# First routed block, position products, expert gates, and the first means of two norms, in a fused four-layer kernel

### Which function is being tuned?

```python
# x: (32, 32, 16, 16); x and t are residual streams, fp32
x = x + linear_attention_conv(_gn(x), ...)                  # L0
x = x + peripheral_conv(_gn(x), ...)                        # L1
t = _to_tokens(x)
t = t + L2_attn_ref(_ln_t(t), ...)                          # four layers, eight heads
t = t + L2_ffn_ref(_ln_t(t), ...)                           # mixture of experts
t = t + L3_attn_ref(_ln_t(t), ...)                          # squared attention and positions
t = t + L3_ffn_ref(_ln_t(t), ...)                           # routed blocks

def _ln_t(v, eps=1e-05):
    m = jnp.mean(v, axis=-1, keepdims=True)
    s = jnp.var(v, axis=-1, keepdims=True)
    return (v - m) / jnp.sqrt(s + eps)

def L2_ffn_ref(x, router_w, router_b, expert_w, expert_b):  # E = 8 experts, K = 2
    router_probs = softmax(x @ router_w + router_b)
    top_p, top_i = jax.lax.top_k(router_probs, K)
    top_p = top_p / jnp.sum(top_p, axis=-1, keepdims=True)
    expert_out = einsum('bnd,edc->bnec', x, expert_w) + expert_b
    gathered = take_along_axis(expert_out, top_i[..., None], axis=2)
    return einsum('bnk,bnkc->bnc', top_p, gathered)

# in L3_attn_ref: the position part beside the scores
    pos_attn = jnp.einsum('nm,bmd->bnd', rel, v)
    scores = where(causal, (q k / sqrt(hd)) ** 2, 0);  self_attn = silu(scores) @ v

# in L3_ffn_ref: a scan over 33 blocks, each of which takes its op from the first token
    op = jnp.argmax(h[0, 0, :NOPS])
    h = jnp.where(p['am'][op], attention(h), h)
    h = jnp.where(p['fm'][op], relu(h @ w1 + b1) @ w2 + b2, h)
```

### What does the change do?

Five places change.

The norm takes a number of chunks whose means are already made. The first mean of the norm before the experts is made at the end of the stage before it, and the first two means of the norm before the squared attention at the end of the expert stage, in banks 2 and 3.

In the choice of experts, the scaling of the gates and the first bf16 part become one product written as fp32, whose upper bf16 halves are read as the first part; three casts fall away. The copies of z are made in two halves of the columns, 32 transfers of 128 KB.

The position products of a group are made in the last two steps of the group before it, one product in each, in place of both at the group's first step.

In the routed blocks, TensorE's first block takes the same form of branches as the later ones. Two warming products come before the reading of the state, three after it. VectorE makes the first choice after scaling the second chunk instead of the first.

```diff
...
 MEAN_BANK = (0, 1, 4, 5)
+LN3_BANK = (2, 3, 4, 5)
 VAR_BANK = (6, 7)
...
-def token_norm(m, sem, name, parts, outs, eps, mean_w, gamma=None, ready=None):
+def mean_product(pe, m, bank, mean_w, part, k, first=True, final=True):
+    return pe.matmul(m.ps[:, bank, :], mean_w[:, :], part[:, k * CH:(k + 1) * CH], start=first, stop=final)
+def token_norm(m, sem, name, parts, outs, eps, mean_w, gamma=None, ready=None, banks=MEAN_BANK, begun=0, means=None):
...
     n = len(parts)
-    mean_ready = sem(name + "_mean_ready")
+    mean_ready = means or sem(name + "_mean_ready")
     centred = sem(name + "_centred")
...
     def run_pe(pe):
-        for k in range(NCH):
+        for k in range(begun, NCH):
             if ready:
...
             for i in range(n):
-                mm = pe.matmul(ps[:, MEAN_BANK[k], :], mean_w[:, :], ch(parts[i], k), start=(i == 0), stop=(i == n - 1))
+                mm = mean_product(pe, m, banks[k], mean_w, parts[i], k, i == 0, i == n - 1)
             mm.then_inc(mean_ready, 1)
...
             for i in range(n):
-                dve.tensor_tensor(ch(outs[i], k), ch(parts[i], k), ps[:, MEAN_BANK[k], :], ALU.subtract).then_inc(centred, 1)
+                dve.tensor_tensor(ch(outs[i], k), ch(parts[i], k), ps[:, banks[k], :], ALU.subtract).then_inc(centred, 1)
         for half in range(2):
...
                                   ALU.mult).then_inc(scaled, 1)
-            if first and k == 0:
+            if first and k == BANKS_FREE - 1:
                 first()
...
                 mm.then_inc(out_ready, 1)
+            pe.wait_ge(added, 1)
+            mean_product(pe, m, MEAN_BANK[0], m.blkmean, m.x, 0).then_inc(m.ln2_means, 1)
...
     parts_made = sem("me_parts_made")
-    repeated = sem("me_repeated")
+    repeated = [sem(f"me_repeated_{half}") for half in range(2)]
     gt_ready = sem("me_gt_ready")
...
-    norm = token_norm(m, sem, "ln2", [m.x], [m.z], EPS_T, m.blkmean)
+    norm = token_norm(m, sem, "ln2", [m.x], [m.z], EPS_T, m.blkmean, begun=1, means=m.ln2_means)
...
-                pe.wait_ge(parts_made, 3 * half + 4)
+                pe.wait_ge(parts_made, 2 * half + 3)
                 for t in range(8 * half, 8 * half + 8):
                     mm = pe.transpose(turned_gates(half)[:, t % 8 * 128:(t % 8 + 1) * 128],
-                                      m.gparts[:, t, :, :].rearrange("p a e -> p (a e)"), m.identb[:, :])
+                                      m.gupper[:, t, :, :, 1].rearrange("p a e -> p (a e)"), m.identb[:, :])
                 mm.then_inc(gt_ready, 1)
...
                                   start=(i == 0), stop=False)
+                if q == NW // J - 1:
+                    pe.wait_ge(added, 1)
+                    mean_product(pe, m, LN3_BANK[0], m.blkmean, m.x, 0).then_inc(m.ln3_means, 1)
                 pe.wait_ge(gated, J * (q + 1))
...
                 mm.then_inc(out_ready, 1)
+            pe.wait_ge(added, 2)
+            mean_product(pe, m, LN3_BANK[1], m.blkmean, m.x, 1).then_inc(m.ln3_means, 1)
...
-            sp.wait_ge(norm.done, NCH)
-            for j in range(J):
-                for e in range(4):
-                    sp.dma_start(m.zrep[32 * e:32 * e + 32, j, :], z[32 * j:32 * j + 32, :]).then_inc(repeated, 16)
+            for half in range(2):
+                part = slice(half * COLS // 2, (half + 1) * COLS // 2)
+                sp.wait_ge(norm.done, NCH // 2 * (half + 1))
+                for j in range(J):
+                    for e in range(4):
+                        sp.dma_start(m.zrep[32 * e:32 * e + 32, j, part], z[32 * j:32 * j + 32, part])\
+                            .then_inc(repeated[half], 16)
...
                 step(dve.reciprocal(share, place))
-                step(dve.tensor_tensor(sel, sel, over(share), ALU.mult))
                 tiles = slice(8 * half, 8 * half + 8)
-                g4 = m.sel2[:, :].rearrange("p (t e) -> p t e", t=G * S)[:, tiles]
-                r4 = m.key[:, :].rearrange("p (t e) -> p t e", t=G * S)[:, tiles]
-                dve.tensor_copy(m.gparts[:, tiles, 0, :], g4).then_inc(parts_made, 1)
-                dve.wait_ge(parts_made, 3 * half + 2)
-                step(dve.tensor_tensor(r4, g4, m.gparts[:, tiles, 0, :], ALU.subtract))
-                dve.tensor_copy(m.gparts[:, tiles, 1, :], r4).then_inc(parts_made, 1)
-                dve.wait_ge(parts_made, 3 * half + 3)
-                step(dve.tensor_tensor(r4, r4, m.gparts[:, tiles, 1, :], ALU.subtract))
-                dve.tensor_copy(m.gparts[:, tiles, 2, :], r4).then_inc(parts_made, 1)
+                step(dve.tensor_tensor(m.gparts[:, tiles, 0, :].rearrange("p t (j e) -> p t j e", j=J),
+                                       sel.rearrange("p (t j) e -> p t j e", j=J),
+                                       share.rearrange("p (t j) -> p t j", j=J).unsqueeze(3)
+                                       .broadcast_to([128, G * S // 2, J, E]), ALU.mult))
+                dve.tensor_tensor(m.gparts[:, tiles, 1, :], m.gparts[:, tiles, 0, :], m.gupper[:, tiles, 0, :, 1],
+                                  ALU.subtract).then_inc(parts_made, 1)
+                dve.wait_ge(parts_made, 2 * half + 2)
+                dve.tensor_tensor(m.gparts[:, tiles, 2, :], m.gparts[:, tiles, 1, :], m.gupper[:, tiles, 1, :, 1],
+                                  ALU.subtract).then_inc(parts_made, 1)
...
                 choose_experts(half)
-            dve.wait_ge(repeated, 16 * J * 4)
             for w in range(NW):
                 k, grp, j = steps_of[w]
+                if w % (NW // 2) == 0:
+                    dve.wait_ge(repeated[w // (NW // 2)], 16 * J * 4)
                 dve.wait_ge(gate_ready, w + 1)
...
-    norm = token_norm(m, sem, "ln3", [m.x], [m.z], EPS_T, m.blkmean)
+    norm = token_norm(m, sem, "ln3", [m.x], [m.z], EPS_T, m.blkmean, banks=LN3_BANK, begun=2, means=m.ln3_means)
...
-            def position(g):
-                pe.wait_ge(v_done, g // 2 + 1)
-                for s in range(S):
-                    pe.matmul(ps[:, 6 + g % 2, N:2 * N], vtok[:, (2 * g + s) * 128:(2 * g + s + 1) * 128],
-                              m.relt[:, s, :], start=(s == 0), stop=(s == S - 1))
+            def position(g, s):
+                if s == 0:
+                    pe.wait_ge(v_done, g // 2 + 1)
+                    if g >= 2:
+                        pe.wait_ge(pv_copied, g - 1)
+                pe.matmul(ps[:, 6 + g % 2, N:2 * N], vtok[:, (2 * g + s) * 128:(2 * g + s + 1) * 128],
+                          m.relt[:, s, :], start=(s == 0), stop=(s == S - 1))
...
                         pe.wait_ge(v_biased, NCH)
-                    if g >= 2:
-                        pe.wait_ge(pv_copied, g - 1)
-                    position(g)
+                        for s in range(S):
+                            position(0, s)
                     pe.wait_ge(v_spread, AH if g < 2 else 2 * AH)
...
                                 mm.then_inc(pv_ready, 1)
+                if g + 1 < G and u0 % UG >= UG - 2 * S:
+                    position(g + 1, u0 % UG // 2 - S)
...
-                if leading:
-                    with pe.If(pe.snap(regs[2]) > 1):
-                        attention()
-                    with pe.Else():
-                        without_attention()
+                with pe.If(pe.snap(regs[2]) < 2):
+                    without_attention()
+                    feed_forward()
+                with pe.Else():
+                    attention()
                     with pe.If(pe.snap(regs[2]) < 3):
...
                         without_feed_forward()
-                else:
-                    with pe.If(pe.snap(regs[2]) < 2):
-                        without_attention()
-                        feed_forward()
-                    with pe.Else():
-                        attention()
-                        with pe.If(pe.snap(regs[2]) < 3):
-                            feed_forward()
-                        with pe.Else():
-                            without_feed_forward()
...
             pe.sem_inc(sets[1]["z2_copied"], NCH)
+            pe.wait_ge(gate.done, BANKS_FREE)
+            keep_busy(pe, m, 0, 2)
             state(pe, "pe", regs, 0)
             with pe.If(running(pe, regs)):
-                pe.wait_ge(gate.done, BANKS_FREE)
-                keep_busy(pe, m, 0, 2)
+                keep_busy(pe, m, 0, 3)
                 pe.wait_ge(gate.done, NCH)
...
     m.sel2 = view(at, "", [nl]); at += nl
-    m.gparts = view(at, "", [G * S, 4, 32], BF16); at += G * S * 64
+    m.gparts = view(at, "", [G * S, 4, 32])
+    m.gupper = view(at, "", [G * S, 4, 32, 2], BF16); at += G * S * 128
     m.stat = view(at, "", [4, G * S * J]); at += 4 * G * S * J
...
         m.classes_stored = ctx.enter_context(nc.semaphore("classes_stored"))
+        m.ln2_means = ctx.enter_context(nc.semaphore("ln2_means"))
+        m.ln3_means = ctx.enter_context(nc.semaphore("ln3_means"))
         m.loaded_kpe = ctx.enter_context(nc.semaphore("loaded_kpe"))
```

### Where does the old version spend its time?

The page is one execution under the profiler, slowest core; times in us unless marked ns, Lnnn a source line. Parts: engine busy times, 40 slices in busy tenths (PEclk is TensorE's granted clock), DMA queues, the critical chain, the costliest instruction groups (busy, mean ns, idle before and its releaser), DMA issues. The chain is left out here.

```text
span 605.7 us, 15495 instructions
## 1 busy us (share of the span) xinstructions
PE 517.7 (85%) x6315; PEld 298.3 (49%) x6320; DVE 411.9 (68%) x772; ACT 304.4 (50%) x526; POOL 158.9 (26%) x210
## 2 busy tenths in 40 slices
PE   7967779998887969887888888789999999999983
PEld 3546544466655622355555544425553654365320
DVE  5568977675454879687888749736766675758453
ACT  4155535234352210359888844345566555655553
POOL 0106413000000000404656500001770285048300
PEclk9587999999999798897999989859999999999978
DMA  7400006000000580000000000000000000000002
GB/s 248 46 1 3 4 18 212 2 1 2 1 2 1 103 176 1 2 1 1 3 1 2 3 18 1 8 13 2 1 3 12 1 2 1 12 1 2 1 7 74
DMA packets 21796, 15.09 MB, mean 25 GB/s; under 512 B 17209, under 2 KB 20313, under 8 KB 21082
## 3 DMA queue, kind: packets, MB, share of 16 engines
q1 hardware_dynamic: 21722, 14.00, 9.5%
HBM read 8.71 MB, written 1.08 MB: 16 GB/s over the span
## 5 line engine op out<-in xcount | busy, mean ns | idle before, releaser
L1978 ACT ACTIVATE R<-ps 128x512 f32<-128x512 f32 x96 | 52.1, 594 | 41.3 <-PE ps L1711 41.3
L2154 DVE TENSOR_REDUCE R<-ps 128x4 f32<-128x1024 f32 x48 | 56.5, 1208 | 10.2 <-PE ps L1697 9.9
L1490 POOL TENSOR_TENSOR R<-R 128x512 f32<-128x512 f32 x32 | 45.3, 1417 | 46.4 <-DVE R L1424 46.4
L2062 POOL TENSOR_TENSOR R<-R 128x512 f32<-128x512 f32 x42 | 53.3, 1269 | 15.7 <-ACT R L1978 15.7
L1424 DVE TENSOR_TENSOR R<-ps,lasting 128x512 f32<-128x512 f32 x64 | 41.2, 686 | 12.6 <-PE ps L1356 12.6
L1711 PE MATMUL ps<-tmpA,R 32*128 32x256 f32 x384 | 49.2, 374 | 0.0
L1697 PE MATMUL ps<-R,tmpA 32*128 32x256 f32 x384 | 47.7, 400 | 0.0
L1457 ACT ACTIVATE R<-R 128x1536 f32<-128x1536 f32 x32 | 47.2, 1477 | 0.1
L1356 PE MATMUL ps<-R,Q 32*128 32x128 f32 (+1 forms) x512 | 31.4, 359 | 14.2 <-ACT R L1473 14.2
L1711 PEld LDWEIGHTS ps<-tmpA,R 32*128 32x128 f32 x384 | 36.3, 185 | 1.0
L1356 PEld LDWEIGHTS ps<-R,Q 32*128 32x128 f32 x512 | 25.4, 192 | 21.7 <-DVE R L1424 18.4
(11 more groups left out here) (325 smaller groups left out, 1101.1 us busy)
## 6 DMA issues: line engine op xcount, KB each, us to landing
R<-z SPq DMA_DIRECT2D x16, 256.0 KB, 5.0
R<-in_qv SPq DMA_DIRECT2D x1, 2560.0 KB
x<-in_x SPq DMA_DIRECT2D x4, 256.0 KB, 3.8
out<-x SPq DMA_DIRECT2D x4, 256.0 KB, 3.0
lasting<-in_lasting SPq DMA_DIRECT2D x1, 811.0 KB, 8.6
early<-in_early SPq DMA_DIRECT2D x1, 793.5 KB, 7.6
scatter<-in_scatter SPq DMA_DIRECT2D x1, 512.0 KB, 6.1
P<-scratch_w SPq DMA_DIRECT2D x16, 32.0 KB, 2.5
```

The source lines that it names most:

```text
L1490: pool.tensor_tensor(diagonal(u), diagonal(u), diagonal(u), ALU.mult).then_inc(diag_squared[1], 1)
L1978: act.activation(m.et[:, g % 2, j, :], ps[:, turned_bank(g, j), :], ACT.Exp)\
L2062: pool.tensor_tensor(m.esum[:, g % 2, two, :], m.et[:, g % 2, two, 0:N], m.et[:, g % 2, two, N:2 * N], ALU.add).then_inc(sg["halves_added" ...
L2154: dve.tensor_reduce(m.parts[:, g % 2, :, a:a + 2, 3 * g].rearrange("p s i -> p i s"), ps[:, a:a + 2, :].rearrange("p i (s m) -> p i s m", ...
```

### How fast was the old version?

| | |
|---|---|
| median of 3 runs | 608.83 us |
| lowest and highest | 606.17 and 614.88 us |
| profiled execution, its own time | 607.85 us |
| its span in the trace | 605.7 us |
| mean granted TensorE clock | 0.931 |
| PE busy | 517.7 us (85%) |
| PEld busy | 298.3 us (49%) |
| DVE busy | 411.9 us (68%) |
| ACT busy | 304.4 us (50%) |
| POOL busy | 158.9 us (26%) |

### What was predicted before the run?

Stages run one after another, each bound by its own chain (VectorE in the expert stage), so gains add: 0.9 + 4.0 + 2.3 + 1.5 + 3.0 = 11.7 us, giving 597.1 us, between 592.0 and 602.5 us.

### Faster or slower?

The edit saved 1.1% of the run time.

The changed kernel took 602.54 us (median of 20 runs, 597.75 to 607.51) against 609.87 us before (604.11 to 620.29): a ratio of 0.9886, 95% interval 0.9856 to 0.9917. It is faster, by 1.1%, which is 6.9 us. Timed a second time the ratio was 0.9936, 0.9886 to 0.9985, which is 3.9 us. The forecast was 597.1 us, with 602.5 us as the upper bound.

A forecast was written before the change was run, and what follows sets the result against it.

The forecast's parts named there:

- the first routed block: TensorE's first routed block: falling through gains about 2 us and five warming products about 1 us, together 3.0 us.
- a branch that falls through: First routed block: avoids TensorE's 3.63 us branch to the far arm; with the choice 0.6 us later, about 2 us gained.
- warming: First routed block, run at half clock: five warming products without a gap bring full clock earlier, about 1 us.
- Norm before the experts and the choice: Early first mean gives 0.9 us; in the expert stage, fewer VectorE operations (1.8 us) and no z wait (2.20 us) give 4.0.
- Norm before the attention: TensorE's means take 5.37 us; two of four made earlier, less a ScalarE table load, gain 2.3 us.
- Position products: At a group's first step in the attention, next scores come some 0.27 us sooner for six groups: 1.5 us.
- The slack of 0.5 us: Attention's other steps: condition of the 1.5 us gain, that their 0.5 us slack takes one position product each.
- The feared way to the other side: 32 transfers cost issue time, second half 10 us late, later choice and new branches lose the rest: about 612 us.

### Why was the prediction too low, point by point?

The changed kernel was forecast at 597.1 us and took 602.54 us, a ratio of 0.9886 (0.9856 to 0.9917) to the kernel before. Of a forecast gain of 11.7 us, 6.9 us came by that ratio, and 3.9 us in a second timing.

Main cause: the first routed block gained nothing (26.36 us before, 26.56 us after, as means of four traces), where 3.0 us had been counted: 2 us for a branch that falls through and 1 us for warming. In the kernel before, TensorE's branch at the block's start jumped over the long attention arm and took 3.63 us (3.63 to 3.72 us in four traces). The new order of arms falls through at the start, where a branch takes 65 ns, but its feed-forward is followed by the attention arm, and the jump over that at the block's end took 4.2 us (4.2 to 4.8 us in four traces). The prediction followed the branch it had removed and didn't ask where the other arm now lay. The products of the block's end hid about 1 us of it, TensorE stood still for 3 to 4 us, and the clock fell: the next block's four projection products took 3.5 us in place of 1.9 us. With the old order alone put back, the long branch was at the start again (3.65 us) and gone from the end, and the time from the last norm's first scaling to the second block's first scores was 24.8 us. So the new order didn't gain 2 us but lost some 1.5 to 1.8 us. With the attention arm taken out of the first block altogether, and the loop made to take such a block, that time was 20.8 to 20.9 us, and the kernel took 594.5 us, with ratios of 0.9704 (0.9659 to 0.9750) and 0.9804 (0.9736 to 0.9871) in two timings, less than the kernel before and the changed one. The same step alone on the kernel before gave 603.4 us, ratio 0.9919 (0.9889 to 0.9949). The Trainium skill, "Runtime: NRT & Kernel Launch", section "Instruction fetch mechanics", says that a taken branch whose target is outside the part of the code that is held makes the engine wait until the target's page is fetched. The traces agree as far as they go: in the first trace of the changed kernel all branches of TensorE from the first block to the last block's last products took 65 to 337 ns except the one over the long arm, and while its 4.2 us lasted the instruction queue moved 0.03 MB. That the branch is the cost is shown by moving and removing it; that it waits for code is the reading of that page.

The three added warming products and the later choice, 1.0 us of those 3.0, are worth nothing in the new order: with the old ones, the same time was 26.29 us beside 26.25 us, and without the arm 20.77 us beside 20.84 us. In the old order they are worth more than forecast: the kernel with the old order and the new warming took 24.8 us there, in one trace, the kernel before 26.4 us. The low clock of the block before was the branch's doing, which parted the warming from the work: with the branch in front the clock in the block's middle was 0.67 and 0.75, and without it 0.92 to 1.00, with the old warming too. So the two terms, the branch and the warming, were counted as if they added, and with no branch in front nothing was left for the warming to gain.

Norm before the experts and the choice: 4.9 us forecast, 4.15 us came, as means of four traces (31.34 to 27.19 us). The mechanism was right. Taking back the early mean cost 0.9 us, the old parts of the gates 1.6 to 2.0 us, and whole transfers of z 2.9 us. What is missing goes with the clock: before, the stretch ended with the last transfer and took 31.3 us whether the clock in it was 0.78 or 0.89; after, it ends with the choice, and takes 26.2 us at a clock of 0.87, which is a gain of 5.1 us, and 27.3 to 27.7 us at 0.81.

Norm before the attention: 2.3 us forecast, 1.8 us came with the loop ahead of it (43.24 to 41.41 us). Only 1.0 us of it is the two early means: with all four made in the stage, at full clock, it took that much longer. The forecast rested on a row of eight mean products that took 5.37 us at a low clock, and two of four traces of the kernel before have them at full clock. The other 0.8 us that came is the clock of these eight traces, and so partly luck: this norm ran at a low clock in three of five traces of the kernel before and its variant, and in one of thirteen of the changed kernel and its variants. Whether the change makes the fall rarer wasn't tested.

Position products: 1.5 us forecast, 0.7 us came over four traces, and 1.0 us went when they were put back at the group's first step. The forecast gave 0.27 us for each of six groups. A group took 9.36 us before and 9.18 us after, in all four traces of each behind the first groups: the step at the group's change became 0.32 us shorter, and two steps became 2.29 us long in place of 2.21 us. The slack of 0.5 us in the steps that took a product over was not quite wide enough, and that was a condition that the forecast had named. The attention's first group, which differs by over 1 us between traces of one kernel, hides part of these 1.1 us.

The sum of what came in the touched stages is 4.15 + 1.8 + 0.7 - 0.2 = 6.5 us. The stretches that the change touches hardly or not at all were 2.6 us longer after than before, as means of the four traces (136.19 against 136.27 us up to the linear attention, 60.54 against 59.15 us in it, 36.17 against 35.56 us in the gate, 193.49 against 192.78 us in the rest), with falls of the clock that occur in traces of both kernels. That a higher share of work makes these falls more frequent is possible and wasn't shown. That leaves 3.8 us between the traces of the two kernels, as in the second timing; the 6.9 us of the first have more runs behind them, 20 of each kernel.

The feared way to the other side, transfers in halves that come late, did not come: 32 issues took 20.6 us in place of 18.8 us for 16, the median transfer landed after 2.4 us in place of 5.0 us, and the second half was there in time.

### What carries over to other kernels?

Removing a jump over a long arm means looking where that arm goes: in a chain of blocks it is passed either before the short arm or behind it, unless it leaves that place of the code altogether. After such an edit, look at the length of all branches of the engine and not only at the one that was edited. Where two things are waited for at one place, as the choice of experts and the transfers are, shortening the one that ends first brings nothing until the other goes too. Before a term of one or two microseconds is taken from a row at a low clock, look whether a further trace has that row at the same clock.

### What did the runs show of the hardware that had not been expected?

A jump of TensorE's sequencer over the attention arm of this kernel cost 3.63 to 3.72 us at the first block's start, 3.65 us there with the old order put back, and 4.2 to 4.8 us at its end (3.4 us in the variant with all means in their own stage), and a stall of that length cost clock as well: the four products behind it took 3.5 us in place of 1.9 us, at a granted clock of 0.53 in place of 1.00. The Trainium skill, "Advanced Engine Details and Errata", section "Control Flow Timing", gives some 108 ns for a compare and branch; the changed kernel's rows show 65 to 337 ns where the arm passed over was short, and over thirty times the page's figure over the long one.

Both kernels have two more long branches at their end, beside and behind TensorE's last products, 3.8 and 5.5 us in the changed kernel and 3.5 and 5.3 us in the one before:

```profile
...
L1937 PEldq COMPARE_BRANCH  x1: 3797/3797/3797, 590.0 to 590.0; - x1
...
L1650 PEldq COMPARE_BRANCH  x1: 5452/5452/5452, 594.0 to 594.0; - x1
...
```

The last additions and the stores of the result run beside them. The second ends near 599.5 us; the last store was issued by 595.15 us, and the stores landed after 3.0 us (median), so by an estimate from these rows the branch may end 1.3 us after the result has landed. Whether the kernel's end waits for it no run shows.

The same work of TensorE, the linear attention, took 58.9, 60.5 or 62.2 us in traces of the changed kernel and 58.7 or 60.4 us in those of the kernel before, with falls of the granted clock (1.00, 0.97, 0.95 in the mean of the stretch) that its own instructions don't explain, since they are the same.
